# Order of the retention scores and the second row-maximum products in each head step of a fused retention and attention block

**Trace summary.** The page is one execution under the profiler, slowest core; times in us unless marked ns, Lnnn a source line. Parts: engine busy times, 40 slices in busy tenths (PEclk is TensorE's granted clock), DMA queues, the critical chain, the costliest instruction groups (busy, mean ns, idle before and its releaser), DMA issues.

```text
span 2434.7 us, 36346 instructions
## 1 busy us (share of the span) xinstructions
PE 2166.4 (89%) x14064; PEld 1156.7 (48%) x14064; DVE 1614.6 (66%) x2811; ACT 977.6 (40%) x1573; POOL 768.4 (32%) x756
## 2 busy tenths in 40 slices
PE   3878898998989899998989999898989999897975
PEld 1544454454545454454545445454544545455332
DVE  5645676667767676776767677676767667675333
ACT  1124444353444444443444444344443434343521
POOL 1212233242434324142433414243332414332212
PEclk8567999999999999999999999999999999998989
DMA  6020403113040301303040221304031130401011
GB/s 200 1 68 1 120 20 98 51 58 92 19 128 23 116 30 63 88 33 114 23 128 23 70 76 54 96 23 129 20 98 51 59 87 23 124 23 69 26 35 31
DMA packets 94284, 157.68 MB, mean 65 GB/s; under 512 B 9248, under 2 KB 38688, under 8 KB 90016
## 3 DMA queue, kind: packets, MB, share of 16 engines
q1 hardware_dynamic: 75680, 121.79, 17.0%
q10 hardware_dynamic: 18432, 33.56, 4.6%
HBM read 82.71 MB, written 39.06 MB: 50 GB/s over the span
## 4 chain that ended last, share of the span: by engine, by line
PE 71%; DVE 12%; issue 7%; ACT 5%; DMA 2%; POOL 2%; SPq 1%; DVEq 1%; ACTq 0%; POOLq 0%
PE psum L434 67%; DVE mx L882 2%; PE psum L575 2%; PE psum L440 1%; DMA d_w<-rows_T 1%; ACT arena L1152 1%; DVE rot L800 1%; DVE hid L977 1%; ACT arena L1181 1%; POOL hid L1362 1%; DVE rsc L843 1%; POOL rs L1353 1%; DMA d_ak<-ak_hi 1%; ACT hid L1213 1%; DVE hid L983 1%
## 5 line engine op out<-in xcount | busy, mean ns | idle before, releaser
L1152 ACT ACTIVATE arena<-psum 128x1024 f32<-128x1024 f32 x512 | 524.4, 1024 | 844.2 <-PE psum L434 843.8
L882 DVE TENSOR_REDUCE mx<-psum 128x2 f32<-128x1024 f32 x512 | 625.1, 1221 | 296.7 <-PE psum L434 295.8
L1362 POOL TENSOR_TENSOR hid<-hid,wbc 128x512 f32<-128x512 f32 x256 | 340.1, 1329 | 1294.1 <-DVE hid L983 1294.1
L434 PE MATMUL psum<-hid,w_down 128*128 128x512 f32 x576 | 322.8, 647 | 1.3 <-POOL hid L1362 1.3
L977 DVE SCALAR_TENSOR_TENSOR hid<-hid,psum 128x512 f32<-128x512 f32 x288 | 197.2, 685 | 175.5 <-ACT hid L1213 175.4
L434 PE MATMUL psum<-aqx,akx 26*128 26x512 f32 x1024 | 264.1, 511 | 50.3 <-issue 34.7
L434 PEld LDWEIGHTS psum<-aqx,akx 26*128 26x128 f32 x1024 | 98.0, 187 | 429.8 <-issue 384.9
L434 PEld LDWEIGHTS psum<-qd,krm 32*128 32x128 f32 x2048 | 289.5, 201 | 12.6
L434 PE MATMUL psum<-qd,krm 32*128 32x128 f32 x2048 | 293.4, 286 | 0.0
L434 PE MATMUL psum<-arena,vt 128*26 128x512 f32 x2048 | 284.6, 629 | 3.3 <-ACT Os L1160 2.0
L434 PE MATMUL psum<-akp,aqp 24*128 24x512 f32 x1024 | 273.6, 530 | 11.8 <-DVE mx L882 9.0
(11 more groups left out here) (177 smaller groups left out, 2648.1 us busy)
## 6 DMA issues: line engine op xcount, KB each, us to landing
wbc<-d_w ACTq DMA_DIRECT2D x128, 256.0 KB, 3.3
aqx<-aqp SPq DMA_DIRECT2D x16, 1024.0 KB, 4.6
akx<-akp SPq DMA_DIRECT2D x16, 1024.0 KB, 7.3
aqp<-d_aq SPq DMA_DIRECT2D x64, 192.0 KB
akp<-d_ak SPq DMA_DIRECT2D x64, 192.0 KB
d_aq<-aq_hi SPq DMA_DIRECT2D x32, 256.0 KB, 2.9
d_ak<-ak_hi SPq DMA_DIRECT2D x32, 256.0 KB, 3.9
x_in<-in_x SPq DMA_DIRECT2D x16, 256.0 KB, 8.9
```

Of the source, the lines that this page charges most:

```text
L434: return pe.matmul(o, l, r, start=start, stop=stop, **kw)
L882: v.tensor_reduce(mx[:, i, h:h + 2], pair(use), AX_X, ALU.max).then_inc(*read(use))
L1152: a.activation(PT[:, k:k + 2, :], pair(use), ACT.Exp).then_inc(*read(use))
L1362: p.tensor_tensor(t, t, wbc[:, e % WB, :], ALU.mult).then_inc(hidw.sem, 1)
```

**Starting point.**

| what | value |
|---|---|
| time, median of 3 | 2447.49 us |
| the profiled execution: its own time / its span | 2436.52 us / 2434.7 us |
| TensorE busy | 2166.4 us (89%) |
| VectorE busy | 1614.6 us (66%) |
| ScalarE / GpSimd busy | 977.6 us (40%) / 768.4 us (32%) |
| mean granted TensorE clock | 0.939 of full speed |
| chain that ended last: TensorE / VectorE / issue / ScalarE | 71% / 12% / 7% / 5% |
| row maxima, `row_max` (512 of them) | 1221 ns each |
| mask, `ret_mask` (256 of them) | 681 ns each |
| retention score passes (2048, eight to a head step) | 286 ns each |
| expert gate or up, last two of three products | 400 to 409 ns each |

**Reference program.**

```python
xn = _layernorm(x)
# retention, 16 heads, key width 8, value width 16
qk = jnp.einsum('bhsd,bhtd->bhst', qr, kr) * mask       # causal, with a decay per head
out = jnp.einsum('bhst,bhtd->bhsd', qk / denom, vr)
...
s = (_silu(g) * out_normed) @ Wo + bo
# attention, 16 heads of width 8
scores = jnp.einsum('bshd,bthd->bhst', q, k) * scale
attn = softmax(scores)                                   # needs a maximum per row
ctx = jnp.einsum('bhst,bthd->bshd', attn, v)
X = X + ctx @ wo
# experts: shared + top 2 of 8, hidden width 256
gate, up = h2 @ e_gate, h2 @ e_up
eout = (silu(gate) * up) @ e_down
...
x = x + s * silu(X + moe_out)
```

**Patch.** TensorE's program calls `ret_scores` ahead of `max_scores` of half 0, and VectorE's calls `ret_mask` ahead of `row_max` of half 0. Nothing else is altered, and no operation is added or left out.

```diff
@@ TensorE, head step @@
                     if Bs:
                         att_scores(b, g, j, 1)
                     if A:
+                        ret_scores(i, n)
                         max_scores(i, n, 0)
-                        ret_scores(i, n)
                     if C:
                         up(c, u)
@@ VectorE, head step @@
                     if C:
                         gate(c, n + U0)
                     if A:
+                        ret_mask(i, n)
                         row_max(i, n, 0)
-                        ret_mask(i, n)
                     if C:
                         up(c, n + U0)
```

**Estimate beforehand.** The prediction took TensorE to set the pace of the head steps in full iterations. It added 48 us there and 25 us in the first iteration, 73 us over 2447 us, and stated 2517 us, range 2470 to 2550 us.

**Outcome.** The kernel now needs 0.87% more time.

The changed kernel takes 2463.39 us (median of 20 runs, 2448.93 to 2483.37), the kernel before 2443.85 us (20 runs beside it). The ratio is 1.0087, with a 95% interval of 1.0063 to 1.0111: slower by about 20 us (15 to 27 us by the interval). The profiled execution of the changed kernel has a span of 2462.2 us (before: 2434.7 us).

What follows compares the result with a forecast made beforehand.

Steps and rivals of the forecast that it cites:

- Narrow products between the pairs: Full iterations: retention passes between score and maxima pairs add 0.1 to 0.3 us a head step, mean 0.2, 48 us.
- I add no wait: Full iterations: VectorE's mask (0.68 us) and row maximum (1.22 us) should still end just before the next maxima pair.
- First iteration: Stage A alone, clock 0.5: retention passes only partly hidden behind the row maximum, +1.6 us a step, 16 steps, 25 us.

**Why the prediction was wrong.**

It added 73 us up (and stated 2517 us, 70 us over its 2447 us) and 20 us came, a ratio of 1.0087. The direction was right; both terms of the sum were too large, and the larger one stood for a cost that doesn't exist.

**Narrow products between the pairs (forecast 48 us): the step that failed.** The argument was that the retention passes between score pair and maxima pair keep the two from overlapping and so cost TensorE 0.1 us a step in head groups 0 and 1 and 0.3 us in 2 and 3. The distance from the score pair to the up product is 1.32 us before and after, in all four groups. In the records the maxima products, which the program issues behind all eight passes, start between the last of them, in group 0 at 0.67 and 0.92 us and in group 2 at 0.79 us, and not when the passes are over. So the new order packs the same products into the same 1.32 us. With the new order in groups 0 and 1 alone the kernel took 2442.99 us against 2447.20 us (ratio 0.998, at most 1.001), so the interleaving costs nothing there. The Trainium skill, page "TensorE: Matmul & The Clock Gate", section "Part 3: Packing small matmuls — row/col tiling", says that a weight load overlaps products in flight only on another row group. The trace shows such a difference in the products: in group 0 the retention passes start with the score pair (both at 1165.07), in group 2, where they need the pair's rows, 0.34 us later (1229.27). For the loads it does not agree: in group 2 the first weight load of the passes starts at 1229.04, while the score pair on the same rows runs from 1228.93 to 1229.42.

**"I add no wait" for VectorE: the miss that hid the true cause.** The prediction compared the end of the row maximum with the next maxima pair and stopped there. The pair is late by 0.09 us in groups 2 and 3. Behind it VectorE has the multiplication by up, which frees PSUM bank 6, and the next gate product is written to that bank. With the mask (the masked copy of the retention scores) ahead of it, the row maximum ends at +3.24 us from the score pair instead of about +1.8 us, and the multiplication at +3.84 us instead of about +3.0 us; the gate was due at +3.64 us and starts at +3.90 us. That is 0.25 us in five steps of 16 in 14 iterations, 17 us by the distances, and the loop of 16 steps took 97.8 us before and 99.0 us after at a granted clock of 1.00. In groups 0 and 1 the retention passes start with the score pair and the mask 0.24 us earlier (1.19 against 1.43 us behind the pair), and the chain ends just in time (0.00 to 0.02 us lost). The runs bear it out: with the new order in groups 2 and 3 alone the ratio is 1.0039 (1.0013 to 1.0066) and the gates wait in just those steps; with TensorE's new order but VectorE's old one, the multiplication comes last of three operations and the ratio is 1.0273; with the multiplication cut to 256 columns the 0.16 us of bank 6 vanish and the 0.09 us stay. The gate product fills the same bank as the up product, so its start has to wait for VectorE's read of the latter; the trace shows it 0.06 us behind the end of that read. Guarding PSUM by the bank is also the simple form of a rule of the Trainium skill, page "PSUM — Partial Sum Buffer", section "PSUM bank collisions raise a hardware error"; no run here breaks it.

**First iteration (forecast 25 us): right mechanism, wrong size.** With stage A alone, the retention passes no longer hide behind the last row maximum. The 15 step distances went from 74.4 to 83.9 us, 9.5 us, and with the new order in this iteration alone the kernel was 7 us slower (ratio 1.0030). An ordinary step grew by 1.1 to 1.5 us (4.2 to 4.6 before, 5.69 after), close to the 1.6 us forecast. But three steps of the old order took 6.1 to 6.5 us and got shorter (5.69 as well): their transposes use bank 5, as the retention scores do, and wait for the mask. In the old order they sat between the mask and the next maxima pair, in the new one they run during the row maximum. Chain of waits of the kernel before, such a step:

```profile
115.77 0.70 DVE rsc L843
...
116.61 1.08 PE psum L575 x4
117.69 0.74 PE psum L434 x2
```

and the timeline of the changed kernel, where the transposes run during the row maximum and the next pair waits for the latter:

```profile
77.13 1.22 DVE L882 TENSOR_REDUCE mx<-psum 128x2 f32<-128x1024 f32 x1
...
77.36 1.09 PE L575 MATMUL psum<-ident,Os 128*128 128x128 f32 x4 [0.45 <-DVE rsc L843]
78.40 0.28 PEld L434 LDWEIGHTS psum<-akp,aqp 24*128 24x128 f32 x2 [0.35 <-DVE mx L882]
```

The prediction took the ordinary step for every step. The first distance shrank too (5.55 to 4.39 us), and the two beside the statistics of the next batch grew by 0.3 and 0.4 us.

**What it left out on the other side.** In step 7 VectorE comes late to the first row maximum, because of the statistics of the next batch. The retention passes ahead of the second maxima pair fill part of that wait: the up product comes 0.13 us sooner in the 13 full iterations that prepare a next batch, under 2 us in all. In the last full iteration, which has none to prepare, that distance is 1.33 us in both orders.

The main cause of the measured outcome is the larger of two chains: in the full iterations 17 us are lost because the mask delays the row maximum and, behind it, the read that frees the gate's bank. The smaller one is the first iteration, with 9.5 us of exposed retention passes. Together that is about 26 us, with the gain of step 7 inside the 17, and 20 us (15 to 27) were measured. That fewer came fits the granted clock, 0.942 in the mean of the changed kernel's runs and 0.937 in 29 runs of the kernel before: runs with 0.941 to 0.943 lie 28 us apart (medians 2464.0 and 2436.2 us, from three and seven runs). It is not shown why the changed kernel was granted more, and the size of each chain rests on the distances, not on times; with the new order in groups 2 and 3 alone the time put the larger one only between 3 and 16 us.

**What to carry to other kernels.**

When two operations are swapped on an engine that isn't the bottleneck, follow every later operation of its queue to the buffer that it frees, not only the two that were swapped: here the third in line held the bank that the bottleneck wanted next. Where TensorE's products are narrow and lie on different rows, compare the starts of the full-height products on both sides of the group, not a sum of the narrow ones. And sum a stage over all its steps: three steps with other work in them were forecast to grow by 1.6 us each and shrank by 0.4 to 0.8 us, 6 us of the 25. Compare a loop with a loop at the same granted clock: a median of one step over iterations at different clocks (1.64 us before and 1.33 us after, in step 0) looks like a gain of the change and is none.

**What the runs showed of the hardware.**

- Two score products, eight retention passes and two maxima products took 1.32 us from the first to the next full-height product in both orders at a granted clock of 1.00, whether the passes shared rows with the score pair or with the maxima pair.
- VectorE's multiplication of 512 columns took 0.68 us, of 256 columns 0.41 us: half the columns saved 0.27 us, which by an estimate from these two leaves 0.14 us that does not shrink with the columns.
- A TensorE product that waited for a VectorE read started 0.05 to 0.06 us after the end of the read in the records (row maximum 1232.17, pair 1232.23; multiplication 1232.77, gate 1232.83).
- The 1.32 us from the second score pair of step 0 to the up product became 2.43 us where the granted clock was 0.50, and a full loop took 97.8 us at 1.00 and 98.5 us with one stretch of 3.4 us at 0.50 in it. Ahead of that 2.43 us, between two iterations, TensorE had been busy for 0.53 of 2.10 us (430.00 to 432.10).
- In group 0 of the changed kernel the two maxima products have their starts 0.25 us apart, the first of them ahead of the last two retention passes (1165.74 against 1165.84 and 1165.96), though all eight passes stand ahead of both in TensorE's program.
